# Normalised x1 transposed by DMA in fp16 halves instead of by TensorE in fp32

### What does this kernel compute?

```python
x = x + conv(layernorm_c(x))        # rfft2, two complex block-diagonal layers, softshrink, irfft2
t = x.reshape(4, 4096, 384)         # x1, in tokens
ti = layernorm(t, eps=1e-5)
h = gelu(ti @ in_weight.T + in_bias)        # 384 -> 1536
t = t + h @ out_weight                      # 1536 -> 384
```

### What does the change do?

The normalised x1 is split in token order, in SBUF: ScalarE copies x3n to the fp16 high half x3s[:, 0] at step 9, VectorE subtracts to get the low half x3s[:, 1]. SyncE then issues one transposing DMA for each half (128 x 1536 fp16 each, SBUF to SBUF), after the spectrum's store of the slot and ahead of the store of the inverse result. The transposed tensor has a tile dimension more, and mm_up reads it with a four-block access pattern. The steps of some side work shift by half a step or more, and all loops over steps and slots become straight-line code.

```diff
-    ([(WD, 2), (L2, 3)], [(NL2, 0), (NL2, 1)]),
-    ([(IH, 0), (WD, 3)], [(TR, 0)]),
-    ([(IH, 1), (TR, 1)], [(TR, 2)]),
-    ([(IH, 2), (TR, 3)], [(IH, 3)]),
+    ([(WD, 2)], [(L2, 3)]),
+    ([(NL2, 0), (NL2, 1)], [(WD, 3)]),
+    ([(IH, 0)], [(IH, 1)]),
+    ([(IH, 2)], [(IH, 3)]),
...
-def run_slots(eng, body):
...
+def run_slots(body):
+    for s in range(NBATCH):
         body(s, s)
...
-            "p (s k n) -> p s k n", s=2, k=KT) for p in range(2)]
+            "p (s t k n) -> p s t k n", s=2, t=TPB, k=KT) for p in range(2)]
+        x3s = sb("x3s", [P, 2, TPB, C], F16)
...
+            def transpose_x(n, like):
+
+                for s, split in ((0, xs_hi), (1, xs_lo)):
+                    sp.wait_ge(split, (n + 1) * TPB)
+                    sp.dma_start_transpose(xT16[like % 2][:, s].rearrange("p t k n -> p (t k) n"),
+                                           x3s[:, s].rearrange("p t c -> p (t c)")).then_inc(xT_in, DMA)
...
+                if like + 1 < NBATCH:
+                    transpose_x(n + 1, like + 1)
                 if has_stage2(like):
                     sp.wait_ge(v_evac, (g + 1) * UG)
                     store_group(g)
...
             def normalise_x1(n, p):
                 dve.wait_ge(t_rstd, n + 1)
+                if not isinstance(n, int) or n >= 1:
+                    dve.wait_ge(xT_in, n * 2 * DMA)
...
-            def xT_low(n, t, p, bk):
-                dve.wait_ge(xT_hi, n * TPB + t + 1)
-                tok = slice(t * P, (t + 1) * P)
-                dve.tensor_tensor(xT16[p][:, 1, :, tok], bk[:, 0:C].rearrange("p (k n) -> p k n", k=KT),
-                                  xT16[p][:, 0, :, tok], ALU.subtract).then_inc(xT_lo, 1)
+            def x1_low(n):
+                for t in range(TPB):
+                    dve.wait_ge(xs_hi, n * TPB + t + 1)
+                    dve.tensor_tensor(x3s[:, 1, t], x3n[:, t], x3s[:, 0, t], ALU.subtract).then_inc(xs_lo, 1)
...
                         if m == 8:
                             normalise_x1(n + 1, q)
+                        if m == 9:
+                            x1_low(n + 1)
...
+            def x1_high(n):
+                for t in range(TPB):
+                    act.wait_ge(t_norm, n * TPB + t + 1)
+                    act.activation(x3s[:, 0, t], x3n[:, t], ACT.Copy).then_inc(xs_hi, 1)
...
+                    if m == 9 and like + 1 < NBATCH:
+                        x1_high(n + 1)
                     side(m, 0)
...
-            def xT(n, t, bk):
-                pe.wait_ge(t_norm, n * TPB + t + 1)
-                for k in range(KT):
-                    mm = pe.transpose(bk[:, k * P:(k + 1) * P], x3n[:, t, k * P:(k + 1) * P], ident)
-                mm.then_inc(xT_done, 1)
-
             def mm_up(n, like, m):
                 c = n * MT + m
                 if m == 0:
-                    pe.wait_ge(xT_lo, (n + 1) * TPB)
+                    pe.wait_ge(xT_in, (n + 1) * 2 * DMA)
...
-                    mm = pe.matmul(bank[m % 2][:, 0:NT], w[:, k, hid], xa[:, s, k], start=(i == 0), stop=(i == last))
+                    mm = pe.matmul(bank[m % 2][:, 0:NT].rearrange("p (t n) -> p t n", t=TPB), w[:, k, hid], xa[:, s, :, k], start=(i == 0), stop=(i == last))
```

More of the change, by code:

```diff
@@ L72 @@
 assert NGRP == NBATCH and LEAD1 % 2 == 0
-WD, HD, L1, L2, IH, IW, TR = "W-DFT", "H-DFT", "L1", "L2", "inverse H", "inverse W", "transpose"
+WD, HD, L1, L2, IH, IW = "W-DFT", "H-DFT", "L1", "L2", "inverse H", "inverse W"
 NHD, NL1, NL2 = "Nyquist H-DFT", "Nyquist L1", "Nyquist L2"
@@ L116, in side_work @@
     if slot + 1 < NBATCH:
-        wanted += [IW, TR]
+        wanted += [IW]
     work = [(m, half, kind, part) for m in range(MT) for half in range(2) for kind, part in SIDE[m][half]
@@ L127, in side_at, with run_steps @@
             if (mm, hh) == (m, half)]
-def run_steps(eng, steps, head, tail, body):
-    for s in range(head):
+def run_steps(steps, body):
+    for s in range(steps):
         body(s, s)
[L135 to L139, removed]
-        body(s, s)
-def run_slots(eng, body):
[L145 to L153, removed]
+def run_slots(body):
+    for s in range(NBATCH):
+        body(s, s)
 def metaformer(nc, x, w1, b1, w2, b2, w_in, b_in, w_out, dft, dft16, signs, ones, out):
@@ L287, in metaformer @@
             "iw_done", "x1_done", "t_stats", "t_mv", "t_vpe", "t_rstd", "t_norm"))
-        xT_done, xT_hi, xT_lo = sem("xT_done"), sem("xT_hi"), sem("xT_lo")
+        xs_hi, xs_lo, xT_in = sem("xs_hi"), sem("xs_lo"), sem("xT_in")
         up_done, gelu_done, h_hi, h_lo, down_done, out_done = (sem(n) for n in (
@@ L296, in metaformer @@
         IW_BANKS = (0, 1, 6, 7)
-        TR_BANKS = (2, 3, 6, 7)
         W_STEPS = KT * MT // 4
-        FIRST2, LAST2 = 3, 2
         LAST_G = LEAD2 - 1
@@ L418, in stage2 @@
                     load_x3(0, 0)
-            run_steps(sp, LEAD2, FIRST2, LAST2, stage2)
+            run_steps(LEAD2, stage2)
             sp.wait_ge(v_evac, LAST_G * UG)
             store_group(LAST_G - 1)
+            def transpose_x(n, like):
[3 more added lines that the diff above has]
+                                           x3s[:, s].rearrange("p t c -> p (t c)")).then_inc(xT_in, DMA)
             sp.wait_ge(win_T, KT * MT)
@@ L426, in _ @@
             load_v(0)
+            transpose_x(0, 0)
             def slot(n, like):
@@ L464, in slot @@
                     store_group(g)
-            run_slots(sp, slot)
+            run_slots(slot)
             last = NBATCH - 1
@@ L530, in stage2 @@
                         pool.tensor_tensor(wout_lo[:, m], wout_raw[:, m], wout_hi[:, m], ALU.subtract).then_inc(wout_step, 1)
-            run_steps(pool, LEAD2, FIRST2, LAST2, stage2)
+            run_steps(LEAD2, stage2)
             for q in range(4):
@@ L541, in slot @@
                     rsqrt3(n + 1)
-            run_slots(pool, slot)
+            run_slots(slot)
         @block.vector
@@ L744, in stage2 @@
                     scales()
-            run_steps(dve, LEAD2, FIRST2, LAST2, stage2)
+            run_steps(LEAD2, stage2)
             def residual(n, t, p, bk):
@@ L811, in _ @@
                     normalise_x1(0, 0)
-            for t in range(TPB):
-                xT_low(0, t, 0, bank[TR_BANKS[t]])
+                if q == 2:
+                    x1_low(0)
             for hb in range(2):
@@ L825, in side @@
                                 stats_x1(n + 1, q)
-                        if kind == TR:
-                            xT_low(n + 1, part, q, bank[b])
                         if kind == WD:
@@ L859, in slot @@
                             normalise_x1(n + 1, q)
+                        if m == 9:
+                            x1_low(n + 1)
                     side(m, 1)
-            run_slots(dve, slot)
+            run_slots(slot)
             final(NBATCH - 1, (NBATCH - 1) % 2)
@@ L1005, in _ @@
                 l2_relu(LAST_G, q, bank[4 + q % 2])
-            for t in range(TPB):
-                xT_high(0, t, 0, bank[TR_BANKS[t]])
+                if q == 1:
+                    x1_high(0)
             for hb in range(2):
@@ L1030, in side @@
                             nyq_gelu((n + LEAD2) // PER_IMG, bank[b])
-                        if kind == TR:
-                            xT_high(n + 1, part, (like + 1) % 2, bank[b])
                 for m in range(MT):
@@ L1045, in slot @@
                         normalise_x(n + LEAD1, like, like % 2)
+                    if m == 9 and like + 1 < NBATCH:
+                        x1_high(n + 1)
                     side(m, 0)
                     side(m, 1)
-            run_slots(act, slot)
+            run_slots(slot)
         @block.tensor
@@ L1221, in mm_down @@
                     mm.then_inc(down_done, 1)
-            run_steps(pe, LEAD2, FIRST2, LAST2, stage2)
+            run_steps(LEAD2, stage2)
             for u in range(UG):
@@ L1253, in _ @@
             pe.wait_ge(nyq_l1_act, LAST_G // PER_IMG + 1)
-            for t in range(TPB):
-                xT(0, t, bank[TR_BANKS[t]])
             for hb in range(2):
@@ L1274, in emptied @@
                     pe.wait_ge(x1_done, (n + 1) * TPB + part + 1)
-                if kind == TR:
-                    pe.wait_ge(xT_lo, (n + 1) * TPB + part + 1)
                 if kind == NHD:
@@ L1312, in side @@
                             iw(n + 1, part, bank[b])
-                        if kind == TR:
-                            xT(n + 1, part, bank[b])
                 for m in range(MT):
@@ L1328, in slot @@
                     side(m, 1)
-            run_slots(pe, slot)
+            run_slots(slot)
             for m in (MT - 2, MT - 1):
```

### What does the profiler show before the change?

How to read it: one execution, slowest core, us unless ns; L and a number is a source line. 1 busy time by engine, 2 the same in 40 slices (tenths; PEclk the granted TensorE clock), 3 DMA queues, 4 the chain that set the end, 5 groups by cost and what they waited for, 6 DMA issues and landing times.

```text
span 2273.8 us, 36318 instructions
## 1 busy us (share of the span) xinstructions
PE 2110.7 (93%) x13340; PEld 1249.7 (55%) x13340; DVE 1341.5 (59%) x2762; ACT 861.5 (38%) x1403; POOL 171.6 (8%) x307
## 2 busy tenths in 40 slices
PE   4567789999999999999999999999999999999999
PEld 2345555555555555555555555555555555555554
DVE  6678766566556656655665565555565554444543
ACT  5446643444444344444434333333333322222221
POOL 2123610000000000000000000000000000000000
PEclk8778889999999999999999999999999999999999
DMA  7756732323334223333323232332222122111100
GB/s 236 205 154 199 207 98 67 95 76 102 108 111 112 71 73 98 98 111 111 100 69 91 60 88 84 84 84 84 56 60 81 57 57 65 45 48 49 42 28 28
DMA packets 162901, 209.89 MB, mean 92 GB/s; under 512 B 20170, under 2 KB 154446, under 8 KB 162772
## 3 DMA queue, kind: packets, MB, share of 16 engines
q1 hardware_dynamic: 157568, 200.98, 31.4%
q10 hardware_dynamic: 5204, 7.11, 1.1%
HBM read 106.60 MB, written 75.50 MB: 80 GB/s over the span
## 4 chain that ended last, share of the span: by engine, by line
PE 68%; DVE 12%; issue 7%; DMA 7%; SPq 3%; ACT 2%; POOL 1%; DVEq 0%; ACTq 0%; POOLq 0%
PE bank L1208 26%; PE bank L1219 25%; PE bank L1062 7%; PE bank L1188 4%; DMA l1in<-gf 4%; DVE z L701 4%; PE bank L1118 3%; SPq L355 3%; PE bank L1193 2%; DVE x L789 2%; DVE region_out L781 1%; DVE stats L757 1%; DMA cols<-spectrum_w 1%; DVE gf L670 1%; DVE region_out L783 1%
## 5 line engine op out<-in xcount | busy, mean ns | idle before, releaser
L1219 PE MATMUL bank<-wout_hi,region_out 128*128 128x384 f16 x3072 | 811.3, 326 | 0.0
L1208 PE MATMUL bank<-region_in,win_hi 128*128 128x512 f16 x2304 | 686.7, 380 | 6.6 <-issue 5.7
L1039 ACT ACTIVATE region_out<-bank,bin_sb,down 128x512 f32<-128x512 f32 x384 | 298.1, 776 | 813.4 <-PE bank L1208 813.4
L1219 PE MATMUL bank<-wout_lo,region_out 128*128 128x384 f16 x1536 | 500.6, 326 | 2.6 <-issue 2.6
L1208 PE MATMUL bank<-region_in,win_lo 128*128 128x512 f16 x1152 | 437.3, 380 | 0.0
L1219 PEld LDWEIGHTS bank<-wout_hi,region_out 128*128 128x128 f16 x3072 | 300.3, 98 | 199.5
L1208 PEld LDWEIGHTS bank<-region_in,win_hi 128*128 128x128 f16 x2304 | 220.4, 98 | 235.7 <-issue 27.7
L783 DVE SCALAR_TENSOR_TENSOR region_out<-region_out,up 128x512 f16<-128x512 f32 x384 | 288.4, 751 | 13.7
L781 DVE TENSOR_SCALAR region_out<-region_out,up 128x512 f16<-128x512 f32 x384 | 184.3, 480 | 186.3 <-ACT region_out L1039 153.0
L701 DVE SCALAR_TENSOR_TENSOR z<-bank,lam,relu 64x192 f32<-64x192 f32 x512 | 212.6, 415 | 34.8 <-ACT relu L930 21.2
L1219 PEld LDWEIGHTS bank<-wout_lo,region_out 128*128 128x128 f16 x1536 | 150.3, 98 | 112.2 <-issue 22.5
(11 more groups left out here) (92 smaller groups left out, 1743.6 us busy)
## 6 DMA issues: line engine op xcount, KB each, us to landing
x<-x_dram SPq DMA_DIRECT2D x36, 768.0 KB, 5.7
cols<-spectrum_w SPq DMA_DIRECT2D x32, 768.0 KB, 6.8
l1in<-gf SPq DMA_DIRECT2D x128, 192.0 KB, 3.9
inverse_h<-y SPq DMA_DIRECT2D x32, 768.0 KB, 4.0
region_in<-inverse_h SPq DMA_DIRECT2D x128, 192.0 KB, 4.3
out_dram<-x SPq DMA_DIRECT2D x32, 768.0 KB, 5.0
x1t<-x_dram SPq DMA_DIRECT2D x28, 768.0 KB, 6.9
spectrum_w<-y SPq DMA_DIRECT2D x92, 192.0 KB, 3.1
```

The lines of the kernel that those rows point to most:

```text
L1039: act.activation(h32[m % HBUF], bank[m % 2][:, 0:NT], ACT.Gelu, bias=bin_sb[:, m:m + 1], scale=down[:, 0:1]).then_inc(gelu_done, 1)
L1208: mm = pe.matmul(bank[m % 2][:, 0:NT], w[:, k, hid], xa[:, s, k], start=(i == 0), stop=(i == last))
L1219: mm = pe.matmul(bank[2 + t][:, 0:C], h16[m % HBUF][:, s, t * P:(t + 1) * P], w[:, m], start=(m == 0 and part == 0), stop=(m == MT - 1 and ...
```

### What were the times without the change?

| | before |
|---|---|
| time, median of 3 runs | 2272.13 us (2271.08 to 2272.34) |
| span of the profiled execution | 2273.8 us |
| TensorE (PE) busy | 2110.7 us (93%) |
| VectorE (DVE) busy | 1341.5 us (59%) |
| ScalarE (ACT) busy | 861.5 us (38%) |
| GpSimd (POOL) busy | 171.6 us (8%) |
| main DMA queue (q1), share of 16 engines | 31.4%, 200.98 MB |

### What was expected?

TensorE was taken to bound the kernel where the change acts. 2272 less 41 for transposes and 5 for loops gave 2226 us; 19 us of stall made it 2245 us, range 2215 to 2390 us.

### Faster or slower?

New time over old: 0.9875, so faster.

The kernel after takes 2244.26 us (median of 4 runs, 2239.96 to 2247.49) against 2271.61 us before; the ratio is 0.9875, 95% interval 0.9854 to 0.9896. It is faster by 1.25%, 27 us.

What follows compares the result with a forecast made beforehand.

Steps and rivals of the forecast that it cites:

- TensorE's time: On TensorE's queue, twelve fp32 transposes per batch leave: 1.28 us per batch, 41 us over 32 batches.
- 19 us of stall: At the next batch's first matmul, TensorE waits 0.6 us per batch for transposing transfers a little slower than plain ones.
- the 6 us counted: Between splits and next batch's first matmul: of some 9 us, splits take about 3, leaving the second transpose about 6.
- The strongest way to the other side: Pair lands 11 us after issue; TensorE stands 4 to 5 us in 31 batches; near 2366 us; chance of slower 0.42.
- Unrolled loops: In the loops over steps and slots, straight-line code saves a few us of issue time, counted as 5.

### Why was the prediction right?

The measured 2244.26 us is within a microsecond of the 2245 us forecast, and the mechanism held: TensorE time left, and a part of it came back as waits for the new transfer. Some terms were off and cancelled.

- **Main cause: TensorE's time.** The step was: TensorE is the limit, twelve fp32 transposes per batch hold it for 1.28 us, 41 us in all. The late batches' slots (a slot is the twelve steps of one batch) shrank from 50.6 to 49.3 us, and TensorE's busy time fell by 38.5 us. With twelve transposes per slot put back on TensorE beside the transposing DMA, nobody waiting for them, the kernel took 1.0010 times the time of before, against 0.9875 without them: the slots grew by 37 us and the gain was gone. So the main cause of the shorter time is that TensorE, busy all the time in these stretches, no longer has these transposes to do.
- **Part given back: waits for the transposed tensor.** The step was 19 us of stall, spread evenly as 0.6 us over 31 batches, for a transposing transfer a little slower than a plain one. No row stood behind the 0.6 us, so that the total came near (24.6 us) is luck, and the place was wrong: it is 14 waits of up to 2.9 us at the ends of the slots where SyncE also stores a spectrum, 0.8 us ahead of the first slot, and none later. The transfer had more time than the 6 us counted: in one such slot the low halves were ready at 906.54 and mm_up could have started at 914.92, 8.4 us later, and a transpose lands 3.8 us after its issue. But its issue began only at 909.43, behind the store. The prediction named that store as standing ahead of the transposes, but did not see that it alone decides. With the two transposes issued ahead of the store the kernel took 0.9721 of the time of before, with a wait of 0.9 us left, that of the first batch; with the transfers left out after two batches, 0.9725. The order on SyncE thus cost about half of what the change could give (27 us gained, 32 us more with the other order).
- **A transposing transfer lands as soon as a plain one, but costs the queue more.** The strongest way to the other side was a transposing transfer of 4.5 us of queue time, and a pair that lands 11 us after issue. The median from issue to landing of a transpose of 384 KB, SBUF to SBUF, is 3.8 us, less than the 4.3 us that 192 KB of plain transfer from HBM took before, and behind the store the pair landed in 6.9 us. That way did not come about. With 60 of the 64 transposes left out, the queue's share of the 16 DMA engines falls from 39.2% of 2245.6 us to 33.1% of 2216.3, so one transpose takes about 2.4 us of all sixteen; the queue's mean before, 31.4% of 2273.8 us for 201 MB, makes 1.4 us for as many bytes. The Trainium skill, "Advanced Engine Details and Errata", section X-Bar Transpose (TRN2), states that on trn2 transposing DMAs are as fast as regular ones. For the landing, this trace agrees; for the time on the DMA engines it does not, by these 2.4 against 1.4 us.
- **Unrolled loops: 5 us.** The kernel before with nothing but its loops unrolled took 0.9969 of its time (0.9950 to 0.9988), and its 8.3 us of issue waits in the slots went. So the size was right for the old kernel. Yet with the loops put back in the new kernel, on all engines but SyncE, the ratio was 0.9850 (0.9828 to 0.9871), not slower than 0.9875. The term isn't additive. The stalls of the old kernel stand at the turns of just those two of its four loops whose repeated passes move packets on the instruction queue again; the new kernel's loops do this in none. Why they don't is open.
- **Missed: the side work's new steps.** The prediction had no term for them. They cut TensorE's waits for VectorE's softshrink from 12.4 to 2.1 us and its Nyquist part from 2.0 us to none, and they delayed the spectrum's store. With the side work back in its old steps, the first waits returned (12.5 and 2.0 us), those for the transposed tensor fell from 24.6 to 4.7 us, and the kernel took 0.9841 of the time of before (0.9818 to 0.9865, which overlaps 0.9854 to 0.9896 with the new steps).
- **Missed: the first batch and the clock.** Ahead of the slots nothing covers the chain of batch 0, and it is 3.9 us longer in the kernel after (22.1 against 18.2 us from its first inverse DFT to its first product). Only 0.8 us of this is TensorE's wait for the transfer; by the trace most of the rest comes from the splits, which ScalarE and VectorE now make ahead of the last softshrink's work (ScalarE waits 4.9 us for their input); no run moved them. And some waits cost more than their length: behind the one of 1.97 us TensorE ran one group of nine matmuls at half the clock, granted 0.66 over the 5 us around it. Three waits had this behind them, some 5 us in all.

The missed terms add up to nearly nothing: about 12 us gained from the softshrink and Nyquist waits and 3 more from the loops' stalls (8.3 us went, 5 were counted) stand against 6 us more of waits for the transposes than forecast, 4 us of the first batch and 5 us of lower clock. That the sum met the time to a microsecond is luck; that a gain was left is not, with 41 us of TensorE's time against 24.6 us of waits.

### What carries over to other kernels?

Where one engine is busy all the time, work that leaves it is worth the full distance of its instructions, and the late, undisturbed slots show that value cleanly. What replaces it must be put in the issuing queue by when its input is ready, not beside the transfer that it resembles: a wait for something later at the head of an in-order queue delays everything behind it. When steps are moved to make room, look at everything that stands behind them in each queue; here the move won 12 us of waits in one place and lost 20 in another.

### What did the runs show of the hardware?

- Issuing a transpose holds SyncE far longer than issuing a plain transfer. One instruction takes 1.27 to 3.19 us (median 1.73), one plain load of 768 KB in the late slots 0.4 us. The pair takes 3.3 us alone in the late slots, 3.6 ahead of the spectrum's store and 4.8 behind it. The view of that line in the kernel after (min/median/max ns, first and last start):

```profile
L411 SPq DMA_TRANSPOSE region_in<-x3s x64: 1273/1725/3194, 309.3 to 2184.2; - x64
...
DMA to landing us min/median/max: 3.6/3.8/7.2
```

- The 64 transposes add 100,000 packets under 512 B (20,170 before, 120,522 after) and take the queue's share of the 16 DMA engines from 31.4% to 39.2%, for 25 MB. The other transfers bore it: TensorE's wait for the L1 input, which a plain transfer brings, is 27.2 us in the slots with the transposes and 26.3 with 60 of them left out. (It was 24.4 us before and 26.8 with just the loops unrolled, so its rise from before is not the transposes'.)
- Reading the moving operand of mm_up as four blocks of 128 columns instead of 512 in a row costs nothing: one hidden tile without side work takes 3.89 us of TensorE after (1894.01 to 1897.90) and 3.90 before (1893.87 to 1897.77).
- A short wait can be followed by half the clock in a kernel that is otherwise at full clock: it was behind waits of 1.97, 2.62 and 2.86 us here, at a cost of some 1.7 us each, and not behind the 11 others at the ends of slots, of 1.36 to 1.77 us; in the kernel after with loops one of 2.2 us had none behind it.
